# TensorE's unit sums behind the rows and half a gate tile, and a reordered chain at a change of chunk

### Which function is being tuned?

```python
xn = layernorm(x)
proj = xn @ W_in.T;  xi, gate = proj[..., :2048], proj[..., 2048:]
u = silu(conv4(xi) + conv_b)                    # causal, 4 taps
ts, B, C = split(u @ W_x.T, (64, 16, 16))       # each divided by its root mean square ("rows")
dt = softplus(ts @ W_dt.T + b_dt)
state = state * exp(dt * A) + (dt * u) * B      # a scan over the tokens, for each n of 16
y = (sum over n of state * C + u * D) * silu(gate)
s = y @ W_out.T
g = silu(xn @ W.T + b + (z * p_mix) @ Bmat * scaling)   # z = xn @ A, p_mix from a router
out = x + s * g
```

### What does the change do?

In ticks 33 to 63 TensorE no longer runs unit 0's sums right behind the x tile: the rows product of the tile before and the first half of the feed-forward or gate tile come ahead of it. The sums of units 1 and 2 stand behind the second half. At a change of chunk the orders on TensorE, ScalarE and VectorE differ. In ticks 16 and 17 the x tile of tick 16 waits for one tile of convolutions fewer, the router's last products go to another bank, `router_z` moves behind VectorE's first unit of the scan, and ScalarE's `finish` of tick 16 moves from behind the first to behind the fourth unit of exponentials.

```diff
@@ -214,7 +214,7 @@
         p_tr = [(ps[1], ps[2]), (ps[4], ps[5])]
         p_zh = ps[7][0:RANK + E, 0:P]
         p_sc = [ps[h][0:NA, 0:TT * E].rearrange("p (a b) -> p a b", a=TT) for h in (7, 4)]
-        p_mix = [ps[7], ps[1]]
+        p_mix = [ps[7], ps[3]]
 
 
         s_const, s_eps = sem("s_const"), sem("s_eps")
@@ -538,7 +538,9 @@
                     pe.wait_ge(ld_xn, 16 * (T // P + 1) * (t // MT - 1))
                 if MT > t > 1:
                     pe.wait_ge(dve_conv, (K_CONV - 1) * (t - 1))
-                elif t >= MT:
+                elif t == MT:
+                    pe.wait_ge(dve_conv, (K_CONV - 1) * (t - 1))
+                elif t > MT:
                     pe.wait_ge(dve_conv, (K_CONV - 1) * t)
                 project(p_x(t), wx[:, t % 2, :], x_of(t), 0)
 
@@ -551,6 +553,7 @@
                 pe.wait_ge(ld_w[t % 2], 16 * (t // 2 + 1))
                 if t % MT == 0 and t > 0:
                     pe.wait_ge(dve_ssn, t // MT)
+                    pe.wait_ge(r_zp, 1)
                 mm(p_ss[0:SS, :], wxx[:, t % 2, 0:SS], uo[:, t % 2, :], start=(t % MT == 0),
                    stop=(t % MT == MT - 1)).then_inc(pe_ss, 1)
 
@@ -572,9 +575,7 @@
                     pe.wait_ge(ld_g[t % 2], 16 * ((t - MT) // 2 + 1))
                     if has_f(t):
                         pe.wait_ge(act_fc, n_f(t))
-                    elif t == MT:
-                        pe.wait_ge(r_zp, 1)
-                    else:
+                    elif t > MT:
                         pe.wait_ge(act_sg, t - MT)
                 ins = project(p_s1, wg[:, t % 2, :], xn1, part)
                 if part == 1:
@@ -615,6 +616,8 @@
                     pe.wait_ge(dve_m, n_mult(gs, q, U - 1))
                 if q == 0 and gs > 0:
                     pe.wait_ge(dve_y, gs)
+                elif q == 0:
+                    pe.wait_ge(r_zp, 1)
                 for n in range(U):
                     ins = mm(p_y, idt[:], hb[:, q, n, :], start=(q == 0 and n == 0), stop=(q == PE_U[c] - 1 and n == U - 1))
                 ins.then_inc(pe_y, 1)
@@ -664,30 +667,37 @@
                     gate_part(t, 0)
                     gate_part(t, 1)
                 elif t < XT:
-                    if t % MT > 0:
+                    rows = t % MT == 0
+                    if not rows:
                         z_of(t - MT)
                     x_first(t)
-                    if t % MT == 0:
-                        rows_of(t - 1)
                     x_second(t)
-                    if t % MT == 0:
-                        mean_squares(t // MT - 1)
-                    sums(gs, 0)
+                    if t < 2 * MT:
+                        sums(gs, 0)
                     if t == LAG:
                         feed_forward(t - 1, 0)
                         feed_forward(t - 1, 1)
+                    if rows:
+                        rows_of(t - 1)
+                    if t > 2 * MT and not rows:
+                        rows_of(t - 1)
                     if has_f(t):
                         feed_forward(t, 0)
-                        if t % MT == 0:
-                            z_of(t - MT)
-                        sums(gs, 1)
+                    else:
+                        gate_part(t, 0)
+                    if rows:
+                        mean_squares(t // MT - 1)
+                    sums(gs, 0 if t >= 2 * MT else 1)
+                    if has_f(t):
                         feed_forward(t, 1)
                     else:
-                        gate_part(t, 0)
+                        gate_part(t, 1)
+                    if rows:
+                        z_of(t - MT)
+                    if t >= 2 * MT:
                         sums(gs, 1)
-                        gate_part(t, 1)
-                    sums(gs, 2)
-                    if t % MT > 0:
+                        sums(gs, 2)
+                    else:
                         rows_of(t - 1)
                     if t < 2 * MT - 1:
                         gate0(t)
@@ -886,7 +896,8 @@
                 if t < 2 * MT:
                     gate0_out(t)
                 gate_out(t)
-                save(gs, 0)
+                if t >= LAG:
+                    save(gs, 0)
                 nc.scalar.preload_act_table_set("natural_log_exp_and_others")
 
             for t in range(TAIL):
@@ -926,11 +937,13 @@
                 rows = t % MT == 0 and t <= XT
                 more = gs + 1 < XT
                 exps(gs, 0)
-                if lagged(t - 1):
+                if t > LAG and lagged(t - 1):
                     finish(t - 1, gs)
+                elif t == LAG:
+                    save(gs, 0)
+                exps(gs, 1)
                 if rows:
                     raw_rows(t // MT - 1)
-                exps(gs, 1)
                 if more and not rows:
                     z_first(gs + 1)
                 exps(gs, 2)
@@ -939,22 +952,19 @@
                     roots(t // MT - 1)
                 elif more:
                     z_second(gs + 1)
-                if rows and t < XT:
-                    x_in(t)
                 exps(gs, 3)
                 save(gs, 2)
-                if rows:
-                    z_first(gs + 1)
-                elif t < XT:
+                if t == LAG:
+                    finish(t - 1, gs)
+                if t < XT:
                     x_in(t)
                 exps(gs, 4)
                 save(gs, 3)
                 if more and not rows:
                     z_third(gs + 1)
                 elif rows:
+                    z_first(gs + 1)
                     z_second(gs + 1)
-                if t == LAG:
-                    f_copy(t - 1)
                 exps(gs, 5)
                 save(gs, 4)
                 if LAG < t < XT and has_f(t):
@@ -962,11 +972,13 @@
                 exps(gs, 6)
                 save(gs, 5)
                 if t == LAG:
-                    f_copy(t)
+                    f_copy(t - 1)
                 if rows:
                     z_third(gs + 1)
                 exps(gs, 7)
                 save(gs, 6)
+                if t == LAG:
+                    f_copy(t)
 
         @block.vector
         def _(dve):
@@ -1180,7 +1192,6 @@
                 conv(MT, k)
             neg_dt(0)
             dt_u(0)
-            router_z()
 
             for t in range(LAG, TAIL + 1):
                 gs, no, j = t - LAG, (t - OLAG) // 2, (t - OLAG) % 2
@@ -1205,7 +1216,9 @@
                         gated(gs - 1)
                     if q == 1 and t > OLAG and j == 0:
                         rest(no - 1)
-                    if rows and q == 3:
+                    if t == LAG and q == 0:
+                        router_z()
+                    if rows and q == 2:
                         norm(t // MT - 1)
                     if q == (5 if rows else 3) and gs + 1 < XT:
                         neg_dt(gs + 1)
```

### What does the profiler show before the change?

How to read it: one execution, slowest core, us unless ns; L and a number is a source line. 1 busy time by engine, 2 the same in 40 slices (tenths; PEclk the granted TensorE clock), 3 DMA queues, 4 the chain that set the end, 5 groups by cost and what they waited for, 6 DMA issues and landing times.

```text
span 2543.9 us, 19717 instructions
## 1 busy us (share of the span) xinstructions
PE 2301.1 (90%) x5404; PEld 982.4 (39%) x5404; DVE 2098.4 (82%) x2547; ACT 1296.1 (51%) x2306; POOL 2003.9 (79%) x869
## 2 busy tenths in 40 slices
PE   7998999999998999999998999999994888888789
PEld 4553444444433343333433333334331333333334
DVE  4433999999997999999998888988889999999901
ACT  4654556666555555555556546554554444544300
POOL 0004899999997899898988998988889999999700
PEclk9998999999998999999999999999997999999999
DMA  4445223333336422233247422332325211211233
GB/s 153 154 145 194 90 81 104 105 100 104 104 114 260 151 95 98 100 120 117 99 129 291 137 95 93 119 121 95 113 78 224 95 65 56 78 64 57 91 133 115
DMA packets 137581, 301.32 MB, mean 118 GB/s; under 512 B 22208, under 2 KB 38848, under 8 KB 133376
## 3 DMA queue, kind: packets, MB, share of 16 engines
q1 hardware_dynamic: 137472, 300.07, 34.8%
HBM read 228.18 MB, written 71.70 MB: 118 GB/s over the span
## 4 chain that ended last, share of the span: by engine, by line
PE 46%; DVE 23%; POOL 18%; issue 7%; ACT 5%; DMA 1%; SPq 0%; DVEq 0%; ACTq 0%; POOLq 0%
PE ps L530 16%; POOL hb L1247 11%; PE ps L604 9%; PE ps L619 8%; DVE hb L1107 8%; DVE da L1107 7%; POOL hb L1259 6%; PE ps L637 6%; DVE ps L1136 3%; ACT da L868 3%; DVE hb L1124 2%; PE da L530 2%; PE ps L606 1%; PE ps L495 1%; PE ps L554 1%
## 5 line engine op out<-in xcount | busy, mean ns | idle before, releaser
L1247 POOL TENSOR_TENSOR hb<-dtu,bb 128x1024 f32<-128x1024 f32 x512 | 1193.4, 2358 | 46.3 <-DVE dtu L1092 46.3
L868 ACT ACTIVATE da<-ndt,aex 128x512 f32<-128x512 f32 x1024 | 682.5, 686 | 857.2 <-DVE hb L1124 596.1
L1259 POOL TENSOR_TENSOR hb<-hb,cb 128x1024 f32<-128x1024 f32 x352 | 828.6, 2357 | 178.5 <-ACT states L875 120.3
L619 PE MATMUL ps<-hb,idt 128*128 128x512 f32 x1024 | 508.4, 632 | 122.7 <-POOL hb L1259 94.5
L637 PE MATMUL ps<-yb,wo 128*128 128x512 f32 x1024 | 474.7, 618 | 59.8 <-DVE xo L1158 49.6
L1107 DVE TENSOR_TENSOR_SCAN hb<-da,hb 128x512 f32<-128x512 f32 x384 | 454.4, 1210 | 42.7 <-ACT da L868 41.6
L1136 DVE TENSOR_TENSOR ps<-ps,hb 128x512 f32<-128x512 f32 x512 | 348.0, 680 | 105.2 <-PE ps L619 97.5
L1107 DVE TENSOR_TENSOR_SCAN hb<-da,states,hb 128x512 f32<-128x512 f32 x320 | 392.2, 1267 | 16.1 <-ACT da L868 15.3
L530 PE MATMUL ps<-xn,wx 128*128 128x512 f32 x768 | 347.2, 605 | 9.3 <-issue 5.2
L619 PEld LDWEIGHTS ps<-hb,idt 128*128 128x128 f32 x1024 | 194.7, 198 | 407.6 <-issue 211.8
L530 PE MATMUL ps<-xn,wg 128*128 128x512 f32 x768 | 343.2, 597 | 3.4 <-DVE yb L1065 2.5
(11 more groups left out here) (127 smaller groups left out, 1724.0 us busy)
## 6 DMA issues: line engine op xcount, KB each, us to landing
wx<-w_in SPq DMA_DIRECT2D x64, 512.0 KB, 3.6
wo<-w_o SPq DMA_DIRECT2D x64, 512.0 KB, 3.4
wg<-w_g SPq DMA_DIRECT2D x48, 512.0 KB, 3.6
u_d<-uo SPq DMA_DIRECT2D x64, 256.0 KB, 2.0
ui<-u_d SPq DMA_DIRECT2D x64, 256.0 KB, 3.2
bb<-bc_d SPq DMA_DIRECT2D x16, 1024.0 KB, 8.6
cb<-bc_d SPq DMA_DIRECT2D x16, 1024.0 KB, 6.6
sgi<-sg_d SPq DMA_DIRECT2D x64, 256.0 KB, 2.8
```

The source lines that it names most:

```text
L619: ins = mm(p_y, idt[:], hb[:, q, n, :], start=(q == 0 and n == 0), stop=(q == PE_U[c] - 1 and n == U - 1))
L868: f(da[:, n, :], ndt[:, gs % 2, :], ACT.Exp, scale=aex[:, gs % 2, k:k + 1]).then_inc(act_da, 1)
L1247: nc.gpsimd.tensor_tensor(hb[:, q], w, bb[:, q * U:(q + 1) * U, :], ALU.mult).then_inc(pool_b, 1)
L1259: nc.gpsimd.tensor_tensor(hb[:, q], hb[:, q], cb[:, q * U:(q + 1) * U, :], ALU.mult).then_inc(pool_c, 1)
```

### What were the times without the change?

| | before |
|---|---|
| median of 3 runs (lowest to highest) | 2543.76 us (2543.21 to 2547.82) |
| profiled execution: its own time, its span | 2546.14 us, 2543.9 us |
| PE busy | 2301.1 us (90%) |
| DVE busy | 2098.4 us (82%) |
| POOL busy | 2003.9 us (79%) |
| ACT busy | 1296.1 us (51%) |
| granted TensorE clock, mean | 0.96 of full speed |
| chain of waits, by engine | PE 46%, DVE 23%, POOL 18%, issue 7%, ACT 5% |

### What was predicted before the run?

Bound: a loop through GpSimd's product, TensorE's unit sums and VectorE's adds, with three engines nearly full. Gains of 40 us in slots, 6 at the head and 5 at changes of chunk sum to 51, so 2493 us (2463 to 2523).

### Did it help?

Change in run time: -3.1%.

The kernel after takes 2465.57 us (median, 2465.31 to 2465.85), the kernel before beside it 2545.03 us: a ratio of 0.9687, with an interval of 0.967 to 0.9704, or 79.5 us less. The profiled execution has a span of 2463.6 us.

The account below looks back on a forecast made before the run.

Parts of the forecast that it names:

- TensorE's wait before unit 0's sums costs twice: Chunk 1: TensorE idles 2.4 us a time before unit 0's sums, which then take 3.44 us where the next take 1.72.
- The rows product fills about 1 us of the wait too: TensorE's wait before unit 0's sums: the change puts the rows product, about 1 us, there beside half a tile, 3.43 us.
- Unit 0's sums start some 2 us later: Slots where TensorE waited: unit 0's sums start later, but less work between and no slow sums bring unit 2 about 3 us earlier.
- unit 2's sums come 1 us later: Slots without TensorE's long wait: unit 2's sums 1 us later, so the slots' gain was taken as 40 us, not 48.
- 16 times 3: TensorE waits in every second slot, so about 3 us gained in each of 16 slots, or 48 us.
- VectorE's idle time as the limit: VectorE has only 2.8 us of idle time in a slot to give, part of it its own issue.
- The head and the changes of chunk, 6 and 5 us: Head: 6 us from the x tile of tick 16 and `router_z` out of TensorE's way; three changes of chunk: perhaps 5.
- The way to a slower kernel: Chunks 1 and 2: if VectorE's adds follow PE order alone, 1 us later in 32 slots, 2576 us; chance of slower 0.06.

### Why was the prediction right in its direction, and where it went wrong?

The forecast was 2493 us (2463 to 2523) and the kernel took 2465.57, a gain of 79.5 us against 51. The main cause is the length of the hand-over on TensorE, which is the time from GpSimd's first product with C to the end of unit 2's sums, in chunks 1 and 2. With TensorE's order in these ticks put back alone the kernel took 2533.85 us, so 68.3 of the 79.5 us are this order.

- **TensorE's wait before unit 0's sums costs twice, and the half tile moved into it is free: right.** In an even tick (one with a feed-forward tile) of chunk 1, the hand-over fell from 15.1 to 10.1 us: 3.4 us because half a tile no longer stands between the units, 1.7 because TensorE no longer idles 4.33 us and then runs at a granted clock of 0.54. The clock's part was seen alone: with only a dummy product in the wait and the old order, the kernel took 2508.91 us, 24.9 us less than without it. The other 43.3 us down to 2465.57 are the place of the half tile; no run had it ahead with the sums still slow.
- **The rows product fills about 1 us of the wait too: wrong.** With the rows product alone moved the kernel took 2531.42 us and the wait stayed 4.32 us; with the half tile alone moved it took 2465.70, all of the gain. From behind unit 2's sums to ahead of the next slot's unit 0 is no move across a hand-over, as TensorE's program goes round.
- **"Unit 0's sums start some 2 us later", so unit 2 is in 3 us earlier: too small.** The 2.4 us of wait were a mean over 40 waits of the whole kernel. In the even ticks, where the loop closed, it was 4.3 us in the steady part of chunk 1 and up to 4.9 in chunk 2, so the half tile (3.4 us) fitted in whole and the sums still began as soon as GpSimd's product was there. The hand-over fell by 5.0 us.
- **The step that failed: in the other slots "unit 2's sums come 1 us later", so that the whole is 40 us.** 68.3 us were measured, and in the odd ticks unit 2's sums came 3.4 us earlier behind GpSimd's product (the hand-over fell from 12.1 to 8.7 us). With the new order in the even ticks alone the kernel took 2504.55 us and in the odd ticks alone 2529.64: 29.3 us of gain, and 4.2 that are hardly clear of the spread, against 68.3 for both. Before the change the even ticks' hand-over closed the loop of two slots, and the odd one was hidden behind it. Once the even one is short, the odd ticks wait 3.31 us and run slow in turn, and two slots take 69.1 us; with both short they take 67.3. So the odd ticks' part was not a price: 39 of the 68.3 us came only when they were added to the even ones.
- **Some luck in the total.** The even slots were put at 48 us, as 16 times 3, though the new order stands in 14 even ticks (34 to 46 and 50 to 62), and brought 29.3 by themselves, the odd ones at a loss and brought the rest. The two errors go against each other, and the time came out 2.6 us inside the lower end of the range.
- **VectorE's idle time as the limit: right as an idea for chunk 1, and set too low.** VectorE was put at 2.8 us of idle time in a slot. From slot to slot it had 3.1 us in chunk 1 and 4.1 in chunk 2, and gave 2.4 in each; it is busy 98% of chunk 1 now and was 91%, and 95% of chunk 2.
- **The head and the changes of chunk, 6 and 5 us: right in size.** They gained 5.5 and 6.9 us by the starts of the slots, and 11 us in the kernel that had only them. At the head the x tile's wait of 4.2 us is gone and the first slot starts 5.1 us earlier.
- **The way to a slower kernel, unit 2's sums 1 us later in each slot, 2576 us:** it did not come about. In 25 of the 30 ticks of chunks 1 and 2 unit 0's sums begin within 0.4 us of the end of GpSimd's product. In five odd ones TensorE's own order holds them up, by 1.4 to 3.4 us, but unit 2's sums end at most 12.2 us behind the product there, and in the kernel before it was at least 12.3 us.

What moved the pace of chunk 1 on from GpSimd and TensorE to VectorE is seen in the chain of waits. These are its shares by line in chunk 1, before (820.89 to 1325.77 us) and after (815.43 to 1286.41 us), and in chunk 2 after (1355.65 to 1831.10 us); L1107, L1136 and L1119, L1148 are VectorE's scan and add, L1247, L1259 and L1260, L1272 GpSimd's products, L619 and L622 TensorE's sums, L604 and L605 its half tiles.

```profile
by line: POOL hb L1247 22.5%; POOL hb L1259 13.3%; PE ps L619 10.8%; issue 10.7%; PE ps L604 9.5%; DVE hb L1107 7.4%; DVE ps L1136 5.4%; DVE da L1107 5.4%; ACT da L868 3.8%; DVE hb L1124 2.1%; ACT L880 1.8%; PE ps L606 1.5%; DVE xc L1076 1.
```

```profile
by line: issue 23.5%; DVE hb L1119 17.9%; DVE ps L1148 12.5%; DVE da L1119 10.5%; ACT da L878 9.2%; DVE xc L1088 4.1%; DVE hb L1136 4.1%; ACT L890 1.9%; ACT xc L791 1.8%; DVE dtu L1104 1.8%; DVE ps L1157 1.1%; POOL hb L1272 1.0%; ACT L901 1
...
by line: POOL hb L1260 23.9%; POOL hb L1272 12.9%; issue 12.2%; DVE hb L1119 9.2%; PE ps L622 9.1%; DVE ps L1148 6.8%; DVE da L1119 5.2%; PE ps L605 4.4%; PE ps L530 4.4%; ACT da L878 2.4%; DVE hb L1136 1.9%; ACT L901 1.9%; PE ps L640 1.4%;
```

In chunk 1 TensorE's sums and half tiles, 20% of the chain before, are not among the shares shown after. In chunk 2 the chain still goes through GpSimd's products and TensorE's sums (9.1%), three of which are slow there. What would shorten the slots further was not tried.

### What carries over to other kernels?

When an engine waits for a result and passes it on in several pieces with other work between them, put that other work ahead of the first piece, as far as it fits into the wait, so that the pieces run close together: 5.0 us less of hand-over in one kind of tick and 3.4 in the other gave 68 us here. Only work from between the pieces counts: a product that stood behind the last piece, moved ahead of the next first one, left the wait at 4.32 us. Take the wait from each kind of tick and not as a mean, and ask of a loop over several slots which hand-over becomes its limit when the first is short: here the order in one kind of tick alone gave 29 us, in the other alone 4, hardly clear of the spread, and in both together 68.

### What did the runs show of the hardware?

- In the kernel before, 16 waits of TensorE of 2.5 to 5.8 us were each followed by sums at about half speed (3.44 to 3.78 us for four records), and 14 of at most 1.32 us by sums at full speed (1.88 to 1.99 us). Between these it went either way: of five waits of 2.2 to 2.3 us in the kernel after, three were followed by slow sums and two by fast ones.
- Matmuls whose result is thrown away, put into such a wait, made the kernel 24.9 us faster.
- A float32 matmul of 128x128 by 128x512 is two records of 0.43 us each at the full clock (16 records in 6.87 us, from 1079.44 to 1086.31 in the kernel before).
